# The product with U of a rotation inside an MLP stage: from one fp32 product to two rounded passes over stacked 64-row parts

**Profiler page.** One profiled execution on the slowest core, in us unless ns is written; L12 is line 12 of the kernel. 1 busy time (PEld: TensorE's weight loads), 2 busy tenths in 40 slices (PEclk: granted clock), 3 DMA queues, 4 the chain that ended last, 5 costly groups with the idle time before them and its releaser, 6 DMA issues. The chain is left out here.

```text
span 2815.0 us, 49871 instructions
## 1 busy us (share of the span) xinstructions
PE 2443.0 (87%) x15225; PEld 2071.6 (74%) x15225; DVE 1450.4 (52%) x2967; ACT 1080.2 (38%) x2298; POOL 930.6 (33%) x1979
## 2 busy tenths in 40 slices
PE   6687979889798797897986657999999999999998
PEld 1566757667576575675754256999999999999998
DVE  3577776767767667667763264233223323333332
ACT  2265555555555455555552120222222222222221
POOL 1054544545545454454554370111111111111110
PEclk9798989989999898998997755999999999999999
DMA  6122121221212212222111631010111011101100
GB/s 216 34 72 60 56 83 46 74 61 56 83 46 73 59 51 63 61 73 61 55 50 39 199 97 44 10 37 27 46 35 41 26 37 31 37 26 37 32 28 26
DMA packets 90996, 160.95 MB, mean 57 GB/s; under 512 B 23488, under 2 KB 34960, under 8 KB 90704
## 3 DMA queue, kind: packets, MB, share of 16 engines
q1 hardware_dynamic: 77840, 110.61, 13.8%
q0 software_dynamic: 11856, 46.60, 5.0%
q10 hardware_dynamic: 1024, 0.26, 0.0%
HBM read 80.23 MB, written 20.30 MB: 36 GB/s over the span
## 5 line engine op out<-in xcount | busy, mean ns | idle before, releaser
L1618 PE MATMUL bank<-h2T,w 128*128 128x256 f32 x4032 | 531.3, 283 | 10.4 <-issue 7.6
L1618 PEld LDWEIGHTS bank<-h2T,w 128*128 128x128 f32 x4032 | 508.2, 191 | 12.0 <-issue 8.8
L1529 DVE TENSOR_TENSOR glo<-bank,ghi 128x256 fp32r<-128x256 f32 x288 | 122.2, 424 | 714.7 <-ACT bank L1499 714.7
L1631 PE MATMUL bank<-w,ghi 128*128 128x288 f32 x2304 | 482.8, 301 | 0.4
L709 ACT ACTIVATE phi<-bank 128x512 fp32r<-128x512 f32 x512 | 303.1, 592 | 306.4 <-PE bank L1003 280.0
L1498 ACT ACTIVATE ghi<-bank,b 128x256 fp32r<-128x256 f32 x288 | 136.9, 475 | 729.1 <-PE bank L1618 729.0
L838 DVE TENSOR_TENSOR plo<-pf,phi 128x512 fp32r<-128x512 f32 x512 | 365.4, 714 | 88.2 <-ACT pf L712 82.5
L831 DVE TENSOR_REDUCE negm<-bank 128x1 f32<-128x512 f32 x512 | 349.1, 682 | 103.9 <-PE bank L975 87.9
L1631 PEld LDWEIGHTS bank<-w,ghi 128*128 128x128 f32 x2304 | 369.4, 189 | 5.7 <-DVE x2T L1539 2.1
L1631 PE MATMUL bank<-w,glo 128*128 128x288 f32 x1152 | 341.2, 296 | 0.0
L712 ACT ACTIVATE pf<-bank 128x512 f32<-128x512 f32 x512 | 303.1, 592 | 0.0
(11 more groups left out here) (217 smaller groups left out, 3560.0 us busy)
## 6 DMA issues: line engine op xcount, KB each, us to landing
xln<-x POOLq DMA_DIRECT2D x16, 1152.0 KB, 6.4
qs<-qkhi SPq DMA_DIRECT2D x192, 72.0 KB
ks<-qkhi SPq DMA_DIRECT2D x192, 72.0 KB
wst<-w_fc POOLq DMA_DIRECT2D x34, 288.0 KB, 3.1
x_d<-xln POOLq DMA_DIRECT2D x32, 288.0 KB, 2.5
xa<-x_d SPq DMA_DIRECT2D x32, 288.0 KB, 2.8
xs<-x_d SPq DMA_DIRECT2D x16, 576.0 KB, 3.8
out<-xs SPq DMA_DIRECT2D x16, 576.0 KB, 2.9
```

The lines of the kernel that those rows point to most:

```text
L1618: mm = pe.matmul(F[ft % 2][:, 0:CH], w1[0:rows, w, ft * PAR:(ft + 1) * PAR], h[0:rows, a, :], start=(i == 0), stop=(i == len(FULL_PASSES) ...
L1631: mm = pe.matmul(Y[2 * tt + half][:, 0:HALF], g[ft % 2][:, span], w2[:, ft, w, half * HALF:(half + 1) * HALF], start=(ft == 0 and i == 0), ...
```

**Timings so far.**

| what | value |
|---|---|
| time, median of 3 runs | 2819.34 us |
| time of the profiled execution | 2816.71 us |
| its span | 2815.0 us |
| TensorE matmul busy, whole span | 2443.0 us (87%) |
| VectorE, ScalarE, GpSimd busy, whole span | 1450.4, 1080.2, 930.6 us |
| MLP, 1755 to 2800 us: TensorE busy | 1034.39 of 1045.00 us, granted clock 1.00 |
| MLP, 1755 to 2800 us: VectorE, ScalarE, GpSimd busy | 313.59, 263.09, 128.09 us |
| clearing the rows 64 to 127 of UT, at 1733.74 us, ahead of the MLP's first transpose | 0.54 us |

**Computes.**

```python
# block
x = x + gate_msa * attention(modulate(layernorm(x)))
h = modulate(layernorm(x))
x = x + gate_mlp * (gelu(h @ W_fc1 + b_fc1) @ W_fc2 + b_fc2)      # FF = 4 * 576
# rotation
U, _ = qr(P)                                    # (576, 64)
R = expm(A)                                     # one 64 x 64 matrix for each batch, A skew
z = einsum('btn,nd->btd', x, U)
z_rot = einsum('btd,bde->bte', z, R)
out = x + einsum('btd,nd->btn', z_rot - z, U)
```

**Change tried.** The product `o` takes dz and U as two rounded parts each. ScalarE writes the rounded dz twice, to rows 0 to 63 and to rows 64 to 127 of `dz_high`; VectorE writes what the rounding left to rows 64 to 127 of `dz_low`, whose rows 0 to 63 are zero. `U2` holds the low part of U in rows 0 to 63 and the rounded U in rows 64 to 127, made once in the setup of the rotation. Two matmuls for each half of the columns give high x low + high x high and low x high; a low x low part is left out. UT keeps 64 rows and lives only in the setup, and `esb` lies over memory that the setup no longer uses. The zero columns that widened `xa` and `xs` to 640 are gone, so the last transpose of a tile takes 64 columns and writes 64 rows.

```diff
-        UT = sb(every, "UT", [PAR, C])
+        U2 = sb(every, "U2", [PAR, C], fp32r)
...
-        xa_wide = sb(every, "xa", [PAR, (KT + 1) * PAR])
-        xa = xa_wide[:, 0:C]
+        xa = sb(every, "xa", [PAR, C])
...
-        esb = [sb(rot, f"esb{i}", [PAR, BATCH, RANK]) for i in range(2)]
+        UT = sb(rot, "UT", [RANK, C])
+        esb = [scratch[:, i * BATCH * RANK:(i + 1) * BATCH * RANK].rearrange("p (b j) -> p b j", j=RANK) for i in range(2)]
...
@@ setup of the rotation, VectorE, behind the last copy to esb
+                rounded = prows[:, :].bitcast(fp32r)
+                dve.tensor_copy(rounded, UT[:, :]).then_inc(ut_done, 1)
+                dve.wait_ge(ut_done, 3)
+                dve.tensor_copy(U2[RANK:PAR, :], f32(rounded)).then_inc(ut_done, 1)
+                dve.tensor_tensor(U2[0:RANK, :], UT[:, :], f32(rounded), ALU.subtract).then_inc(ut_done, 1)
...
-        dzT = sb(mlp, "dzT", [PAR, PAR])
+        dz_high = sb(mlp, "dz_high", [PAR, PAR], fp32r)
+        dz_low = sb(mlp, "dz_low", [PAR, PAR], fp32r)
...
@@ MLP, ScalarE, behind the two GELUs of the step after z
                         unit = EXTRAS.get(ft - 1)
+                        if unit and unit[0] == "z" and extra_exists(n, unit):
+                            act.wait_ge(k_full, k_use(n, unit) + 1)
+                            for row in (0, RANK):
+                                act.activation(dz_high[row:row + RANK, :], G[K_POS[unit] % 2][0:RANK, 0:PAR], ACT.Copy).then_inc(dz_hi, 1)
...
@@ MLP, VectorE
-                dve.memset(xs_wide[:, :, C:(KT + 1) * PAR], 0.0).then_inc(padded, 1)
-                dve.memset(UT[RANK:PAR, :], 0.0).then_inc(padded, 1)
+                dve.memset(f32(dz_low[0:RANK, :]), 0.0).then_inc(padded, 1)
...
                     elif kind == "z":
-                        dve.tensor_copy(dzT[:, :], G[pos % 2][:, 0:PAR]).then_inc(k_free, 1)
+                        dve.wait_ge(dz_hi, 2 * ((it - 1) * CT + tt) + 2)
+                        dve.tensor_tensor(dz_low[RANK:PAR, :], G[pos % 2][0:RANK, 0:PAR], f32(dz_high[0:RANK, :]),
+                                          ALU.subtract).then_inc(k_free, 1)
...
@@ MLP, TensorE
-                        pe.transpose(there[:, 0:PAR], src[:, KT * PAR:(KT + 1) * PAR], ident[:, :]).then_inc(k_full, 1)
+                        pe.transpose(there[0:REM, 0:PAR], src[:, KT * PAR:C], ident[:, :]).then_inc(k_full, 1)
...
-                            pe.matmul((here, there)[half][:, 0:HALF], dzT[:, :], UT[:, half * HALF:(half + 1) * HALF],
-                                      start=True, stop=True).then_inc(k_full, 1)
+                            bank, cols = (here, there)[half][:, 0:HALF], slice(half * HALF, (half + 1) * HALF)
+                            pe.matmul(bank, dz_high[:, :], U2[:, cols], start=True, stop=False)
+                            pe.matmul(bank, dz_low[:, :], U2[:, cols], start=False, stop=True).then_inc(k_full, 1)
```

More of the change, by code:

```diff
@@ L1186, in _ @@
                 pool.memset(mhalf2[:, :], -0.5).then_inc(fixed2, 1)
-                pool.memset(xa_wide[:, C:(KT + 1) * PAR], 0.0).then_inc(fixed2, 1)
-                pool.wait_ge(fixed2, 2)
+                pool.wait_ge(fixed2, 1)
                 chunk_invert(pool, 0, 0)
@@ L1226, in _ @@
                 for half in range(2):
-                    dve.tensor_scalar(UT[0:RANK, half * HALF:(half + 1) * HALF], PB[3 + half][0:RANK, 0:HALF], su[:, 0:1], None, ALU.mult).then_inc(ut_done, 1)
+                    dve.tensor_scalar(UT[:, half * HALF:(half + 1) * HALF], PB[3 + half][0:RANK, 0:HALF], su[:, 0:1], None, ALU.mult).then_inc(ut_done, 1)
                 for v in range(NV):
@@ L1352, in _ @@
                         pe.wait_ge(e_done, f - 1)
-                    pe.matmul(PB[2 + f % 2][0:rows, :], UT[0:RANK, f * PAR:f * PAR + rows], flat(R), start=True, stop=True).then_inc(e_mm, 1)
+                    pe.matmul(PB[2 + f % 2][0:rows, :], UT[:, f * PAR:f * PAR + rows], flat(R), start=True, stop=True).then_inc(e_mm, 1)
         rot.close()
@@ L1358, in build @@
         every.enter_context(mlp)
-        xs_wide = sb(mlp, "xs", [PAR, CT, (KT + 1) * PAR])
-        xs = xs_wide[:, :, 0:C]
+        xs = sb(mlp, "xs", [PAR, CT, C])
         h2T = [sb(mlp, f"h2T{i}", [PAR, A_PARTS, CH], fp32r) for i in range(2)]
@@ L1395, in build @@
         xs_in, xs_out = sem("xs_in"), sem("xs_out")
-        mod_done, h_hi = sem("mod_done"), sem("h_hi")
+        mod_done, h_hi, dz_hi = sem("mod_done"), sem("h_hi"), sem("dz_hi")
         k_full, k_free = sem("k_full"), sem("k_free")
@@ L1400, in build @@
         padded = sem("padded")
-        PADS = 6
+        PADS = 5
         outc = out.rearrange("b (t p) c -> b p t c", p=PAR)
@@ L1642, in extra @@
                             pe.wait_ge(ln2, (n + 1) * CT + tt + 1)
-                            src = xa_wide[:, :]
+                            src = xa[:, :]
                         else:
                             pe.wait_ge(x2_done, 2 * CT * (n - 1) + 2 * tt + 2)
-                            src = xs_wide[:, tt, :]
+                            src = xs[:, tt, :]
                         pe.wait_ge(k_free, use + 1)
```

**Effect.** The edit hardly moved the run time (-0.49%).

| what | before | after |
|---|---|---|
| time, median | 2817.4 us (6 runs, 2815.29 to 2822.41) | 2804.85 us (6 runs, 2799.35 to 2807.42) |
| ratio, 95% interval | | 0.9951 [0.9938, 0.9964] |
| span of the profiled execution | 2815.0 us | 2800.6 us |
| TensorE matmul busy | 2443.0 us | 2425.3 us |
| ScalarE busy | 1080.2 us | 1097.4 us |

The kernel is faster by 12.6 us, 0.36 to 0.62%.

What follows compares the result with a forecast made beforehand. TensorE was taken to set the pace in the MLP stage, so its queue is paid in full. Terms: -13.4 (loop) + 0.3 (tail) - 0.5 (clearing) = -13.6 us, to 2805.7 us; predicted 2806 us, range 2800 to 2813.

Steps and rivals of the forecast that it cites:

- the tail: Last two products, bare chain at the end: split about 0.6 us more, product 0.45 us less each; 0.3 us lost.
- The price of the product: MLP loop: product with U costs 0.53 us instead of 0.98 us; 30 products between fc1 and fc2 give 13.4 us.
- The split: MLP loop: copies and subtraction take about 0.9 us after the z product, 0.5 us more, within 2.7 us slack.
- The way to slower: MLP loop: ScalarE's copies late behind GELUs, each of 30 products waiting 0.8 us, about 2830 us; chance of slower 0.03.
- Ahead of the MLP: Before the MLP stage: the cleared rows of U are gone, 0.5 us gained.
- the new operations on U: Ahead of the MLP: three new vector operations fall beside the stores of E; no cost charged.
- The narrower transposes: The narrower last transpose was taken as even, no gain or loss.

**Why the prediction was right in the whole and wrong in the tail.**

**The main cause.** The kernel went from 2817.4 to 2804.85 us because the product with U takes less of TensorE's time. TensorE runs the MLP almost without a gap (busy for 1034.39 of 1045.00 us before), so this product was paid in full, and the rounded passes are cheaper: one fp32 product of two halves cost 0.98 us of TensorE's queue, two rounded passes of two halves cost 0.53 us, and 30 of them stand in the plain loop. The step with the product fell from 4.24 to 3.80 us and the loop from 1047.20 to 1034.01 us, 13.2 us. With all else of the change kept and each half of the product put back to one fp32 matmul (of the rounded dz with both parts of U), the step was 4.24 us again and the kernel took 2820.1 us, no faster than before the change (2816.61 us beside it). The Trainium skill says in "FP8 and Floating Point Precision", section "TensorE Precision Notes", that true fp32 goes through the array in four passes. The trace comes near that: half an fp32 product took 0.49 us, 3.7 times the 0.133 us of a rounded matmul of the same width, and two rounded passes in its place take a little over half of its time.

**The price of the product** was forecast at 0.245 us for each recorded fp32 matmul and 0.133 us for a rounded one, from the distances between starts: 13.4 us in 30 products, measured 13.2 us. With one of the two passes left out, the step took 3.54 us against 3.27 us of a step without the product, again the 0.133 us of each matmul, so no hidden cost lies beside them.

**The split hides behind fc1 and fc2.** The split is the work that makes the parts of dz: two copies with rounding on ScalarE and a subtraction on VectorE. Forecast: dz ready about 0.9 us after the `z` product that makes it, some 0.5 us later than before, out of a slack of 2.7 us. Measured: it is ready 1.0 us after it, 2.1 us before the product with U. The way to slower, a product that waits for ScalarE behind the GELUs, did not come about.

**Ahead of the MLP** 0.5 us were forecast from the clearing that is gone, and 0.72 us came; the new operations on U were forecast to fall beside the stores of E, and VectorE still waits 1.52 us after them. The narrower transposes were taken as even: their step takes 3.82 us before and after.

**The tail is the term that was mis-sized.** The tail is the work on the last two tiles, which has no fc1 or fc2 beside it. The prediction charged 0.6 us a tile for the split there and gave back 0.45 us for the product, 0.3 us lost in all; 2.02 us were lost. The split's own term was right: TensorE's wait ahead of the product grew from 0.47 to 1.13 us in each tile. What was left out is TensorE's clock. In the traces of before and after, the second tile's `z`, the same ten matmuls, took 1.35 us at a granted clock of 1.00 (2.4 GHz) before and 2.47 us at 0.50 (1.2 GHz) after: 1.1 us of the 2.0 us. The second tile's transposes took 0.35 us more, up to that `z`. The product that was to give back 0.45 us in the second tile gave nothing for the same reason: from its start to the store 1.79 us before, 1.88 us after. The first tile, at the lower clock in both kernels for most of its `z` and all of its product, did better than forecast: its product gave back 0.64 us and its `z` 0.23 us. With matmuls on unused data put into TensorE's waits in the tail, both `z` took 1.35 us and the tail 11.32 us instead of 14.53 us, with the split unchanged. The Trainium skill says in "TensorE: Matmul & The Clock Gate", section "What's actually happening", that a clock gate is set by how busy TensorE has been of late. That agrees with this tail: with the split, TensorE waits longer and works in shorter pieces, and stayed at 0.50; filled, it stayed at 1.00. But with the split and the fp32 product both in place, where the first tile's product took 2.26 us as it did before the change, the second `z` took 2.47 us too, so the shorter product alone isn't the reason. In each of the three traces with the split and no filling (two passes, one pass, the fp32 product) it took 2.47 us. There is one trace of the kernel before, so that its tail recovers the clock each time is not shown.

**Partly luck.** The prediction named 2806 us and 2804.85 us came. Its sum took 13.6 us off a base of 2819.34 us, the median of three runs; six runs give 2817.4 us, and 12.6 us came off. The base was 1.9 us too high and the gain 1.0 us too large, so that the one error hid part of the other.

The rest of the 14.4 us between the two profiled spans is 1.3 us in the conditioning, the attention and the setup of the rotation, 0.8 us in the first two fc1 of the MLP, which ran at a mean granted clock of 0.60 instead of 0.50, and 0.3 us behind the last store. The first of these stretches differs by up to 6.6 us, and the second by up to 0.7 us, among the four traces in which the kernel is the same there, so neither is shown to come from the change.

**What to carry to other kernels.**

Where one engine has no gap, price each of its instructions by the distance from start to start in the steady loop, in a step with the work and a step without it; here two such differences gave the gain of the loop to within 2%. Work moved to engines that wait anyway was free here only inside that loop: look at the places where the chain is bare, above all the end, and price it there at the granted clock of that place. A bare chain has a second price: with longer waits for TensorE the next matmuls can stay at the lower clock, here 2.47 us for what took 1.35 us.

**What the runs showed that was not expected.**

In the tail, the work on the last two tiles, putting 38 matmuls of no use into TensorE's waits shortened the chain by 3.2 us, since every product of it then ran at a granted clock of 1.00. A transpose cut from 128 to 64 columns of weights, with 128 columns streamed, was no shorter here: its weight load went from 0.14 to 0.11 us, but its matmul took 0.27 us and its step in the loop 3.82 us either way.
